# First stage of an attention and gated-FFN kernel: values ahead of keys, four x buffers, other transfer order

**Profiler page.** How to read it: one execution, slowest core, us unless ns; L and a number is a source line. 1 busy time by engine, 2 the same in 40 slices (tenths; PEclk the granted TensorE clock), 3 DMA queues, 4 the chain that set the end, 5 groups by cost and what they waited for, 6 DMA issues and landing times.

```text
span 2589.4 us, 40793 instructions; the slowest of 8 cores (2583.8 to 2589.4 us)
## 1 busy us (share of the span) xinstructions
PE 2491.0 (96%) x13536; PEld 1005.2 (39%) x13536; DVE 1576.6 (61%) x1671; ACT 1384.1 (53%) x1476; POOL 132.9 (5%) x252
## 2 busy tenths in 40 slices
PE   0879999999999999999999999999999999999999
PEld 0434444333333333333333333333333444444444
DVE  2355636688888888888888888888888300000000
ACT  2556633477777777777777777777777200000000
POOL 0000000000000000000000000000000000000000
PEclk9989999999999999999999999999999999999999
DMA  7533304322233233223223322332322675555552
GB/s 157 144 124 140 131 18 72 51 50 42 41 62 58 50 57 62 50 42 50 46 53 59 58 42 42 54 52 53 57 50 42 162 156 106 113 107 107 113 106 49
DMA packets 56058, 195.78 MB, mean 76 GB/s; under 512 B 6960, under 2 KB 7088, under 8 KB 51632
## 3 DMA queue, kind: packets, MB, share of 16 engines
q0 software_dynamic: 34688, 126.04, 29.4%
q1 hardware_dynamic: 21168, 67.14, 7.4%
HBM read 298.21 MB, written 16.78 MB: 122 GB/s over the span
## 4 chain that ended last, share of the span: by engine, by line
PE 94%; DMA 3%; ACT 2%; DVE 1%; issue 0%; POOL 0%; DVEq 0%; SPq 0%; ACTq 0%; POOLq 0%
PE ps L378 36%; PE ps L432 21%; PE ps L331 11%; PE ps L346 10%; PE ps L270 8%; PE ps L308 3%; PE ps L353 2%; DMA xs<-x_n 2%; DMA cs<-sin_t 1%; PE ps L262 1%; ACT xb L632 1%; PE ps L365 1%; DVE st_sb L451 1%; PE ps L279 0%; PE ps L284 0%
## 5 line engine op out<-in xcount | busy, mean ns | idle before, releaser
L691 ACT ACTIVATE ptab<-ps,negb_sb 128x1024 bf16<-128x1024 f32 x1024 | 1084.5, 1111 | 341.3 <-PE ps L331 338.1
L557 DVE TENSOR_TENSOR acc<-acc,ptab 128x1024 f32<-128x1024 f32 x736 | 900.9, 1224 | 182.5 <-ACT ptab L691 145.9
L378 PE MATMUL ps<-xn,ring 128*128 128x512 bf16 x4096 | 974.4, 381 | 0.0
L378 PEld LDWEIGHTS ps<-xn,ring 128*128 128x128 bf16 x4096 | 358.9, 98 | 577.9 <-issue 215.8
L611 DVE SCALAR_TENSOR_TENSOR out_sb<-ps,bo_sb,xr_sb 128x512 f32<-128x512 f32 x32 | 22.5, 746 | 520.2 <-PE ps L432 520.2
L331 PE MATMUL ps<-qa,kv 64*128 64x512 bf16 x2048 | 311.8, 382 | 3.0 <-DVE ncol L484 2.2
L346 PE MATMUL ps<-ptab,kv 128*64 128x512 bf16 x2048 | 269.1, 384 | 0.1
L432 PE MATMUL ps<-kv,ring 128*128 128x512 bf16 x1024 | 226.4, 379 | 0.0
L331 PEld LDWEIGHTS ps<-qa,kv 64*128 64x128 bf16 x2048 | 71.2, 93 | 221.9 <-issue 221.9
L346 PEld LDWEIGHTS ps<-ptab,kv 128*64 128x64 bf16 x2048 | 96.8, 109 | 143.0 <-issue 84.2
L432 PEld LDWEIGHTS ps<-kv,ring 128*128 128x128 bf16 x1024 | 100.1, 98 | 121.0 <-issue 0.4
(11 more groups left out here) (77 smaller groups left out, 1458.5 us busy)
## 6 DMA issues: line engine op xcount, KB each, us to landing
xs<-x_n SPq DMA_DIRECT2D x32, 1024.0 KB, 5.0
ring<-wg_t POOLq DMA_DIRECT2D x64, 512.0 KB, 5.1
ring<-wu_t POOLq DMA_DIRECT2D x64, 512.0 KB, 5.5
ring<-wd_t POOLq DMA_DIRECT2D x64, 512.0 KB, 5.1
ring<-wq_t POOLq DMA_DIRECT2D x16, 512.0 KB, 5.2
spill<-gst SPq DMA_DIRECT2D x32, 256.0 KB, 5.4
ring<-wo_t POOLq DMA_DIRECT2D x16, 512.0 KB, 6.6
xr_sb<-xr_t SPq DMA_DIRECT2D x16, 512.0 KB, 7.1
```

The costliest lines, as they stand in the source:

```text
L378: mm = t.matmul(bank(6 + up), wslot(wi)[:, 128 * dc:128 * (dc + 1)], xn[:, 8192 * th + TW * dc:8192 * th + TW * (dc + 1)], start=(dc == 0) ...
L557: v.tensor_tensor(acc[:, :], before, ptab[:, o:o + 1024], ALU.add).then_inc(ve_ad, 1)
L691: s.activation(ptab[:, o:o + 1024], ps[:, 1024 * u:1024 * (u + 1)], AF.Exp, bias=negb_sb[:, :], scale=0.125).then_inc(ac_exp, 1)
```

**Old kernel.**

| | before |
|---|---|
| timed runs, us | 2589.93, 2591.14, 2591.51 |
| profiled execution, us | 2590.89 |
| its span on the slowest core, us | 2589.4 |
| TensorE busy over the span | 96% |
| VectorE, ScalarE busy | 61%, 53% |
| share of TensorE in the chain that ended last | 94% |
| share of the transfers of x in that chain | 2% |
| share of the sine table's transfers in that chain | 1% |

**Task.**

```python
B, T, D = 2, 4096, 2048; HQ, HKV, HD = 32, 8, 64; DIM_HIDDEN = 8192
xn = layernorm(x)
Q, K = rope(xn @ Wq.T + bq, xn @ Wk.T + bk)      # 32 query heads, 8 key heads of 64
V = xn @ Wv.T + bv                                # K and V shared by 4 query heads each
attn = softmax(Q @ K.T / sqrt(HD)) @ V
out = x + (attn @ Wo.T + bo) + (silu(xn @ w_gate.T) * (xn @ w_up.T)) @ w_down.T
```

**Modification.** The first stage's loop runs in groups of four value chains and then four key chains, with the halves of later tiles turned at fixed places (`_turns`). x gets four buffers in place of two. The value weights come in four pieces that wait for x tiles 2 and 3, all key weights follow behind them, and x tiles 4 to 6 wait for the key weights. The second half of tiles 0 to 3 is turned through banks 0 and 1 of PSUM, all other halves through banks 6 and 7 as before. The first six ring tiles are issued one by one between the cosine and sine tables, where they were issued together after the fourth value chain. The orders of VectorE's and ScalarE's work follow.

```diff
...
     per = [1 if c == 0 else 2 - _on_pe(c, 1) for c in range(16)]
     return sum(per) * (b // 16) + sum(per[:b % 16 + 1])
 
+
+
+def _turns(g):
+
+    first = {7: [(4, 0), (4, 1)], 8: [(5, 0), (5, 1)], 9: [(6, 0), (6, 1)], 10: [(7, 0), (7, 1)],
+             11: [(8, 0)], 12: [(8, 1), (9, 0)], 13: [(9, 1), (10, 0)], 14: [(10, 1)], 15: [(11, 0), (11, 1)]}
+    if g < 16:
+        return first.get(g, [])
+    n = 4 * (g // 8 + 1) + g % 8 // 2
+    return [(n, g % 2)] if n < NTILE else []
 
 
 _NC_CACHE = {}
...
 
     esA = ExitStack()
     sbA = lambda n, s, d: esA.enter_context(nc.sbuf_tensor(n, list(s), d))
-    xs = sbA("xs", (128, 2 * D), F32)
+    xs = sbA("xs", (128, NXS * D), F32)
     xb = sbA("xb", (128, 2 * D), BF16)
     cs0 = sbA("cs0", (128, 2 * TW), F32)
     ev_sb = sbA("ev_sb", (128, 2 * TW), BF16)
...
     ps = es.enter_context(nc.psum_tensor("ps", [128, 4096], F32))
     bank = lambda n: ps[:, 512 * n:512 * (n + 1)]
 
+    def turn_half(n, g):
+
+        return ps[:, 0:1024] if n < 4 and g == 1 else ps[:, 3072:4096]
+
     def kt(p):
         return kv[:, PBLK * p:PBLK * p + 4096]
 
...
 
             if g == 0:
                 t.wait_ge(ac_xn, n + 1)
-            if n > 0 or g > 0:
+            if n >= 4:
                 t.wait_ge(ac_te, 2 * n + g)
+            elif n > 0:
+                t.wait_ge(ac_te, 2 * n - 1 + g)
             for dc in range(8):
                 o = D * (n % 2) + 128 * (8 * g + dc)
-                mm = t.matmul(ps[:, 3072 + 128 * dc:3072 + 128 * (dc + 1)], xb[:, o:o + 128], idn_sb[:, :],
+                mm = t.matmul(turn_half(n, g)[:, 128 * dc:128 * (dc + 1)], xb[:, o:o + 128], idn_sb[:, :],
                               start=(dc % 4 == 0), stop=(dc % 4 == 3), skip_group_check=True)
             mm.then_inc(pe_t, 1)
 
...
         for n in range(4):
             transp(n, 0)
             transp(n, 1)
-        for tt in range(NTT):
-            half = tt % 2
-            t.wait_ge(ac_te, 8 * (tt + 1))
-            for s in range(4):
-                i = 4 * tt + s
-                n = i + 4
-                if tt == 0:
-                    t.wait_ge(d_wk[s], 16)
-                proj(i, wk_sb[:, 2048 * s:2048 * (s + 1)], half)
-                if n < NTILE:
-                    transp(n, 0)
-                if i == 0:
-                    t.wait_ge(d_wv, 16)
-                if i >= 2:
-                    t.wait_ge(ac_v, i - 1)
-                for dc in range(NDC):
-                    o = 8192 * half + TW * dc + 128 * s
-                    t.matmul(bank(4 + i % 2), xn[:, o:o + 128], wv_sb[:, TW * dc:TW * (dc + 1)],
-                             start=(dc == 0), stop=False)
-                t.matmul(bank(4 + i % 2), ones_bf[:, :], bv_sb[:, :], start=False, stop=True).then_inc(pe_v, 1)
-                if n < NTILE:
-                    transp(n, 1)
-                rotate(i)
+        def keys(i):
+            tt, s = i // 4, i % 4
+            if s == 0:
+                t.wait_ge(ac_te, 8 * (tt + 1))
+            if tt == 0:
+                t.wait_ge(d_wk[s], 16)
+            proj(i, wk_sb[:, 2048 * s:2048 * (s + 1)], tt % 2)
+
+        def vals(i):
+            tt, s = i // 4, i % 4
+            t.wait_ge(ac_te, 2 * (i + 1))
+            if i >= 2:
+                t.wait_ge(ac_v, i - 1)
+            for dc in range(NDC):
+                if i == 0 and dc % 4 == 0:
+                    t.wait_ge(d_wv[dc // 4], 16)
+                o = 8192 * (tt % 2) + TW * dc + 128 * s
+                t.matmul(bank(4 + i % 2), xn[:, o:o + 128], wv_sb[:, TW * dc:TW * (dc + 1)],
+                         start=(dc == 0), stop=False)
+            t.matmul(bank(4 + i % 2), ones_bf[:, :], bv_sb[:, :], start=False, stop=True).then_inc(pe_v, 1)
+
+        for g in range(8 * NTT):
+            tt, k = g // 8, g % 8
+            if k < 4:
+                vals(4 * tt + k)
+            else:
+                keys(4 * tt + k - 4)
+            if g >= 16:
+                for n, part in _turns(g):
+                    transp(n, part)
+            if k == 0 and tt > 0:
+                rotate(4 * tt - 1)
+            if k > 4:
+                rotate(4 * tt + k - 5)
+            if g < 16:
+                for n, part in _turns(g):
+                    transp(n, part)
         for oc in range(NQC):
             t.wait_ge(d_w[oc % RING], 16 * (oc // RING + 1))
             for th in range(2):
                 pi = 32 + 2 * oc + th
                 proj(pi, wslot(oc), th)
-                if pi > 32:
-                    rotate(pi - 1)
+                rotate(pi - 1)
         rotate(NPROJ - 1)
 
         def scores(b):
...
             v.wait_ge(pe_nm, pi + 1)
             v.tensor_reduce(ncol[:, pi:pi + 1], bank(3), AX.X, ALU.max).then_inc(ve_red, 1)
 
-        stats(0)
-        stats(1)
-        shift(0)
-        stats(2)
-        shift(1)
-        stats(3)
-        shift(2)
-        stats(4)
-        shift(3)
-        stats(5)
-        shift(4)
-        shift(5)
-        for i in range(NTILE):
+        for n in range(4):
+            stats(n)
+            shift(n)
+        def keys(i):
             tt, oc = i // 4, i % 4
             cs, need = (1, 32) if tt == 7 else (0, 32 * (tt + 1))
-            rope_cos(i, cs, need)
-            if i + 6 < NTILE:
-                stats(i + 6)
-            rope_rest(i, cs, kt(oc)[:, TW * tt:TW * (tt + 1)])
-            if i + 6 < NTILE:
-                shift(i + 6)
+            return i, cs, need, kt(oc)[:, TW * tt:TW * (tt + 1)]
+
+        for n, i in ((4, 0), (5, 1), (6, 2), (7, 3), (8, -1), (9, -1), (10, 4), (11, 5), (12, 6), (13, -1)):
+            late = n >= 10 or i < 0
+            if late:
+                stats(n)
+                shift(n)
+            if i >= 0:
+                pi, cs, need, dst = keys(i)
+                rope_cos(pi, cs, need)
+                rope_rest(pi, cs, dst)
+            if not late:
+                stats(n)
+                shift(n)
+        for n in range(8, NTILE):
+            tt, pair = n // 4, n % 4
+            before = {0: 4 * tt - 1, 3: 4 * tt + 1}.get(pair, -1)
+            if before >= 0:
+                i, cs, need, dst = keys(before)
+                rope_cos(i, cs, need)
+            if n + 6 < NTILE:
+                stats(n + 6)
+            if before >= 0:
+                rope_rest(i, cs, dst)
+            if pair >= 2:
+                i, cs, need, dst = keys(4 * tt + 2 * pair - 4)
+                rope_cos(i, cs, need)
+                rope_rest(i, cs, dst)
+            if n + 6 < NTILE:
+                shift(n + 6)
+        i, cs, need, dst = keys(31)
+        rope_cos(i, cs, need)
+        rope_rest(i, cs, dst)
         for pi in range(32, NPROJ):
             oc, th = (pi - 32) // 2, pi % 2
             need = 32 if th == 1 else 32 * 7
...
             s.wait_ge(ve_nm, n + 1)
             if n >= 2:
                 s.wait_ge(pe_t, 2 * (n - 1))
-            s.activation(xb[:, D * (n % 2):D * (n % 2 + 1)], xs[:, D * (n % 2):D * (n % 2 + 1)], AF.Identity,
+            s.activation(xb[:, D * (n % 2):D * (n % 2 + 1)], xs[:, D * (n % NXS):D * (n % NXS + 1)], AF.Identity,
                          bias=nm_sb[:, n % 4:n % 4 + 1], scale=rs_sb[:, n % 4:n % 4 + 1]).then_inc(ac_xn, 1)
 
         def turned(n, g):
             half, sub = (n // 4) % 2, n % 4
             s.wait_ge(pe_t, 2 * n + g + 1)
             dst = xn[:, 8192 * half + 4096 * g:8192 * half + 4096 * (g + 1)].rearrange("q (c w) -> q c w", c=8)
-            src = ps[:, 3072:4096].rearrange("q (c w) -> q c w", c=8)
+            src = turn_half(n, g).rearrange("q (c w) -> q c w", c=8)
             s.copy(dst[:, :, 128 * sub:128 * (sub + 1)], src).then_inc(ac_te, 1)
 
         def evict(pi, b_ap):
...
                 s.wait_ge(pe_nm, pi)
             s.activation(sq_sb[:, :], bank(pi % 2), AF.Square, bias=b_ap).then_inc(ac_sq, 1)
 
-        rstd(0)
+        for n in range(2):
+            rstd(n)
+            norm(n)
         for n in range(4):
-            rstd(n + 1)
-            norm(n)
             turned(n, 0)
             turned(n, 1)
-        rstd(5)
-        norm(4)
-        for i in range(NTILE):
-            n = i + 4
-            evict(i, bk_sb[:, i % 4:i % 4 + 1])
-            if n < NTILE:
-                turned(n, 0)
-            if n + 1 < NTILE:
-                norm(n + 1)
+            if n < 2:
+                rstd(n + 2)
+                norm(n + 2)
+
+        def stored(i):
             s.wait_ge(pe_v, i + 1)
             dst = kv[:, :].rearrange("q (p e) -> q p e", p=4)[:, :, 4096 + 128 * i:4096 + 128 * (i + 1)]
             s.copy(dst, bank(4 + i % 2).rearrange("q (p e) -> q p e", p=4)).then_inc(ac_v, 1)
-            if n < NTILE:
-                turned(n, 1)
-            if n + 2 < NTILE:
-                rstd(n + 2)
+
+        for g in range(8 * NTT):
+            tt, k = g // 8, g % 8
+            if k < 4:
+                stored(4 * tt + k)
+            else:
```

(49 more changed lines are left out.)

**Estimate beforehand.** TensorE was taken to set the first stage's pace after a late start and one stop; 62 + 225 + 4 + 18 = 309 us in place of 371.7, about 62 us gained, gives 2529 us, likely 2514 to 2555.

**After the run.** The kernel now needs 1.4% less time.

The changed kernel takes 2554.7 us (2554.40 to 2554.78) against 2591.1 us: the ratio is 0.9861, 95% interval 0.9848 to 0.9875, so about 36 us or 1.4% are gone. Of each kernel those executions are compared in which no die ran at a lowered clock; the profiled executions are of that kind.

The account below looks back on a forecast made before the run.

Parts of the forecast that it names:

- the start: First stage: with x alone on the DMA engines, value and key chains of the first four tiles run from about 30 us.
- The step that failed: First stage before the change: tile 4's chains begin only at 146.7 us, then 225 us of nearly continuous TensorE to the queries.
- The sum: First stage's end, at the query projections: 62 + 225 + 4 + 18 = 309 us in place of 371.7.
- the first key chain: First stage before the change: the first key chain comes at 77.8 us, because x and weights share DMA engines.
- The 27 us: First stage: the chain waits 27 us for the sine table behind six ring tiles; spreading them keeps this wait away.
- The waits for turned halves: Tiles with both halves turned through the same two banks: TensorE waits for ScalarE's copy, 1.25 us or more each, 18 us altogether.
- the turning itself: First stage, tiles 4 to 7: their turning still lies ahead and costs 4 us.
- The reason given: Turned halves: both go in a row through the same two banks, with ScalarE's copies queued behind evictions; 18 us.
- The first group: First stage: four value and four key chains run from about 30 to 62 us, then tile 4's chains start.
- The reason for the late start: First stage before: x and weight transfers share the DMA engines and only two x tiles can be in flight; start at 77.8 us.

**Why the prediction was right on the side and wrong on the size.**

The main cause of the 36 us is the earlier start of the dense work: the first dense chain of the first stage came at 34.2 us in place of 69.7, and that lead of 35.5 us is, within 2 us, what the whole kernel gained. (A dense chain is 16 matmuls of 512 columns.) Beside it a stop of 20 us in tiles 4 to 7 went, but new waits in the same tiles took as much. The prediction had the side, and the start nearly (30 us forecast). It forecast a gain of 62 us and a time of 2529 us; 2554.7 lies at the far edge of its range of 2514 to 2555, and the gain forecast is 1.7 times too large.

**The step that failed: which tile stood at 146.7 us.** The prediction read a key chain at 146.7 us in the chain of waits before as the first of token tile 4 and took 225 us for all that follows. It was the first of tile 6. That view follows one chain back, and it had left TensorE for the transfer of the sine table, so it does not show TensorE's work beside it; the timeline shows tile 4's first chain at 108.7 and tile 5's at 117.2 us. The sum lacked the chains of two tiles: tiles 4 to 7 take 35.0 us without a stop (measured on the kernel before with only the six ring tiles, the first weights of the query projections, issued one by one), and from 146.7 us on only 19.9 us of that were counted. This is 15 us of the 25 by which the stage's end was missed (309 forecast, 333.8 measured). In the same way the value chain at 77.8 us was called the first key chain, which came at 69.7; that did not enter the sum.

**The stop was 20 us, not 27.** The 27 us in the chain of waits are the table's landing time. TensorE itself stood for 19.9 us, and with the ring tiles issued one by one and nothing else changed the kernel took 2567.0 us, 22 less than before.

**That gain and the early start did not add up.** The stop is worth 22 us for itself. The whole early start was not measured alone; where only the start came earlier, by 14.6 us, the kernel took 17 us less with the stop as long as before, so a lead there does reach the end. With 35 us the two would make 57, and 36 were measured. In the changed kernel the six ring tiles can be issued at once again for no loss (2554.2 to 2555.1 us): where the stop had been, tiles 4 to 7 were now slower for another reason. From tile 4's first chain to tile 8's it took 57.9 us before, stop included, 35.0 us in the old order without the stop, and 61.5 us after the change.

**The waits for turned halves were forecast, and at about their size.** The prediction put 18 us on them and 4 on the turning itself; TensorE waited 20.7 us for the copies between 60 and 135 us. What it did not have is the clock behind these waits: four chains, at 71.4, 81.0, 109.1 and 132.9 us, took 5.1 to 5.3 us where others take 3.45 to 3.61, each at a mean granted clock of 0.67 or 0.68; that is some 7 us, 5 of them ahead of tile 8's first chain. With tiles 4 to 11 turned at least a chain ahead of their use, four second halves in other banks and the x transfers of tiles 4 to 6 let go earlier, the stretch shrank from 61.5 to 44.6 us and the kernel took 2538.2 us, so these waits lay on the path. The reason given, two halves through the same two banks with the copies queued behind evictions, holds for part of it. With other banks for the second halves of tiles 5 to 7 alone the kernel gained some 4 us. Of the 20.7 us, 10.6 stood at tiles 4 to 7, each turned right ahead of its own value chain, with no chain in between to cover ScalarE's copies. The other 10.1 (2.58, 1.64 and 5.85 us) stood at tiles 9 to 11, which have three or four chains between their turning and their own value chain: there the copy that frees the banks stood in ScalarE's queue behind normalizations and evictions. How the 16 us of the earlier turning divide between turning, banks and ScalarE's order was not tried.

**The sum, mended.** The forecast terms with the missing tiles are 62 + 35.0 + 22 + 205.1 (tile 8 to the queries, before) = 324 us; measured are 71.4 + 61.5 + 200.9 = 333.8. The first group ended 9 us later than forecast (a start at 34.2, and tile 4 turned only behind the last key chain), the second took 4.5 us more than 57, and the steady part 4.2 us less; TensorE has no waits there any more, where six of 1.0 us stood before.

**The reason for the late start was half right.** The prediction named shared DMA engines and two x buffers. The runs show a loop of transfer, statistics and normalization, in which a tile's normalization stood behind the statistics of the next tile. The shared engines show in the third tile's transfer, 13.9 us beside the weights before the change where the next two took 7.2 and 5.8. On the kernel before, the new order of normalization alone brought the first dense chain to 55.1 us, four buffers alone to 55.2. In the changed kernel two buffers give 37.3, weights that do not wait for x give 36.5, all parts together 34.2. What four buffers carry beyond the start is the steady part: with two, VectorE waited 43.5 us for x from 60 us on, and the kernel took 2570.6 to 2577.6 us. Two other parts were not tried by themselves: the order of values and keys, and the other banks for the second halves of tiles 0 to 3. Before the change the first chain waited 1.35 us for the last copy, and each second half 1.25 us for the copy of the first; after it neither waits.

**The rest was unchanged,** as forecast: from the first query chain to the end it took 2217.7 us before and 2219.3 after.

**What to carry to other kernels.**

Before you count work "from here on" in a chain of waits, find in the engine's own timeline which piece of work stands there; where the chain leaves an engine for a transfer, that engine may have worked on beside it. When two delays are removed at once, measure each alone, and then look at the same stretch after the change: here a stop of 20 us went and a new set of waits took its place in the same tiles. Data that an engine turns for itself should be made ready at least one long chain ahead of its use, the copy that frees its buffer should not stand behind other long work in the copying engine's queue, and a load loop with few buffers should not have a tile's release stand behind the next tile's arrival.

**What the hardware showed beside that.**

The low clock did not follow each short wait. Value chains of 16 matmuls behind the same pair of waits (1.25 to 1.29 and 1.35 us) took 5.30 us at 81.0 us and 3.61 us at 90.2 us; the mean granted clock was 0.68 over the first, so part of it ran at the lower of the two levels (1.2 and 2.4 GHz), and 1.00 over the second. That costs 1.7 us. Which of two nearly equal waits is followed by it can't be told from the rows.

Four x tiles landed by 21.3 us when the value weights were held behind the third and fourth of them, by 27.5 us beside the value weights in four pieces that were not held, and by 37.5 us beside one key block and the value weights in one piece of 2 MB (four buffers alone on the kernel before). The Trainium skill, "DMA: Bandwidth & Descriptors", section "Queues, rings and completion order", has each engine take turns between the queues that have work, a packet at a time; that x is slowed but not stopped by the weights agrees with it. Why the 37.5 is so much later than the 27.5 was not tried.
